# Splitting the next graph's odd samples behind the gate arithmetic instead of ahead of it

**Profile.** One profiled execution on the slowest core, in us unless ns is written; L12 is line 12 of the kernel. 1 busy time (PEld: TensorE's weight loads), 2 busy tenths in 40 slices (PEclk: granted clock), 3 DMA queues, 4 the chain that ended last, 5 costly groups with the idle time before them and its releaser, 6 DMA issues.

```text
span 671.4 us, 12977 instructions
## 1 busy us (share of the span) xinstructions
PE 619.4 (92%) x3784; PEld 525.9 (78%) x3784; DVE 495.6 (74%) x2028; ACT 418.4 (62%) x824; POOL 339.7 (51%) x255
## 2 busy tenths in 40 slices
PE   3799898889999999999999999999999987989893
PEld 2679677677979797979797979797979766778772
DVE  6958889888888888888888888888878754433331
ACT  4544546385858585858585858585858556656661
POOL 2200314045848484748484848584858445443554
PEclk9898999999999999999999999999999999999998
DMA  8237231537474747565756575747465587676543
GB/s 305 88 93 247 79 124 51 172 106 203 100 183 125 184 126 183 127 175 134 178 132 175 135 179 130 184 125 181 129 174 157 110 221 166 149 162 144 125 97 50
DMA packets 102710, 99.14 MB, mean 148 GB/s; under 512 B 9056, under 2 KB 80480, under 8 KB 102368
## 3 DMA queue, kind: packets, MB, share of 16 engines
q1 hardware_dynamic: 80048, 81.39, 39.3%
q0 software_dynamic: 22592, 16.92, 16.6%
HBM read 73.97 MB, written 26.21 MB: 149 GB/s over the span
## 4 chain that ended last, share of the span: by engine, by line
PE 78%; DVE 8%; issue 4%; DMA 3%; ACT 3%; POOL 1%; SPq 1%; POOLq 0%; another core or an unknown queue 0%; DVEq 0%; ACTq 0%
PE Y L570 10%; PE C L502 8%; PE C L503 7%; PE C L504 7%; PE G L680 7%; PE G L502 5%; PE G L504 5%; PE G L503 5%; PE G L570 3%; PE H L545 2%; PE H L546 2%; PE H L547 2%; PE Y L578 2%; PE H L513 2%; PE M L508 2%
## 5 line engine op out<-in xcount | busy, mean ns | idle before, releaser
L951 POOL DMA_INDIRECT out<-y_t,xt x132 | 212.6, 1610 | 190.5 <-DMA out<-y_t,xt 117.2
L966 POOL DMA_INDIRECT routed<-row,at_u x112 | 118.5, 1058 | 121.3 <-DVE at_u L1154 88.7
L502 PE MATMUL C<-cv_h,w_hi 128*128 128x256 f32 (+1 forms) x432 | 131.4, 304 | 3.3 <-ACT tz L852 1.4
L503 PE MATMUL C<-cv_l,w_hi 128*128 128x256 f32 (+1 forms) x432 | 124.7, 289 | 0.0
L504 PE MATMUL C<-cv_h,w_lo 128*128 128x256 f32 (+1 forms) x432 | 124.4, 288 | 0.0
L502 PEld LDWEIGHTS C<-cv_h,w_hi 128*128 128x128 f32 x432 | 82.9, 192 | 6.3 <-issue 3.1
L503 PEld LDWEIGHTS C<-cv_l,w_hi 128*128 128x128 f32 x432 | 82.8, 192 | 1.4
L504 PEld LDWEIGHTS C<-cv_h,w_lo 128*128 128x128 f32 x432 | 82.8, 192 | 0.7
L570 PE MATMUL Y<-ge,w_t 128*128 128x256 f32 x228 | 60.9, 389 | 4.3 <-issue 1.3
L680 PE MATMUL G<-ex,msg_t 128*128 128x512 f32 x128 | 58.9, 603 | 0.3 <-ACT gh L873 0.3
L570 PEld LDWEIGHTS Y<-ge,w_t 128*128 128x128 f32 x228 | 38.8, 189 | 22.0 <-issue 18.4
(11 more groups left out here) (250 smaller groups left out, 1623.3 us busy)
## 6 DMA issues: line engine op xcount, KB each, us to landing
w_t<-w_all SPq DMA_DIRECT2D x66, 256.0 KB
adj<-adj_t SPq DMA_DIRECT2D x16, 1024.0 KB
xt<-routed SPq DMA_DIRECT2D x66, 144.0 KB, 2.4
w_t<-w_all SPq DMA_DIRECT2D x66, 136.0 KB
x_ln<-x SPq DMA_DIRECT2D x16, 256.0 KB, 6.4
x_res<-x SPq DMA_DIRECT2D x16, 256.0 KB
wd<-w_all SPq DMA_DIRECT2D x16, 256.0 KB
out<-x SPq DMA_DIRECT2D x15, 256.0 KB
```

Source lines behind the costliest of these rows:

```text
L502: pe.matmul(psum, hi(w), rhs_h, start=start, stop=False)
L503: pe.matmul(psum, hi(w), rhs_l, start=False, stop=False)
L951: nc.gpsimd.indirect_dma_start(out=out, out_offset=bass.IndirectOffsetOnAxis(ap=xt[j][:, t, R_ID:R_ID + 1].bitcast(U32), axis=0), in_=y_t[ ...
L966: nc.gpsimd.indirect_dma_start(out=routed, out_offset=bass.IndirectOffsetOnAxis(ap=at_u[:, n:n + 1], axis=0), in_=row[:, n // TOP, :], in_ ...
```

**Old kernel.**

| | before |
|---|---|
| median of 3 runs | 672.93 us |
| the profiled execution, its own time | 673.18 us |
| its span in the profile | 671.4 us |
| TensorE matmul (PE) busy | 619.4 us (92%) |
| VectorE (DVE) busy | 495.6 us (74%) |
| ScalarE (ACT) busy | 418.4 us (62%) |
| GpSimd (POOL) busy | 339.7 us (51%) |
| TensorE's share of the chain that ended last | 78% |
| VectorE's share of that chain | 8% |
| TensorE matmul busy from 78 to 106 us (28 us, graph 2) | 25.55 us |

**Reference program.**

```python
def reference(x, adj, ...):              # x (16, 512, 128), adj (16, 512, 512)
    xn = layernorm(x)
    h = relu(bn1(conv1(xn)))             # 1 tap
    x_conv = relu(bn2(conv2(h)) + xn)    # 17 taps
    s = xn @ w_se.T + b_se
    A = exp(-dist(s, s)) * adj
    x_nmp = A @ relu(xn @ w_msg.T + b_msg)
    gi = concat(x_conv, x_nmp) @ w_ih.T + b_ih
    gh = xn @ w_hh.T + b_hh
    r, z = sigmoid(gi_r + gh_r), sigmoid(gi_z + gh_z)
    n = tanh(gi_n + r * gh_n)
    x = x + (1 - z) * n + z * xn
    xm = layernorm(layernorm(x)) * gamma + beta
    w = softmax of the 2 largest of xm @ Wr + br
    return x + sum_e w[e] * (gelu(xm @ W1[e] + b1[e]) @ W2[e] + b2[e])
```

**Change tried.** VectorE's split of the next graph's odd samples, `first(g + 1)`, moves from before the gate's addition `tr + C2` to behind the subtraction that ends `gr`. TensorE's wait for gate_step before `conv_sum` is dropped: the wait for odd_split now stands behind that addition in VectorE's order.

```diff
@@ TensorE, iteration
                 pe.wait_ge(odd_split, g + 1)
-                if tail:
-                    pe.wait_ge(gate_step, 2 * d + 2)
                 conv_sum(0, 5)
                 if tail:
                     pe.wait_ge(gru_step, 3 * d + 3)
@@ VectorE, iteration
                 nc.vector.scalar_tensor_tensor(out=gr[:], in0=tz[:], scalar=1.0, in1=xlT[:], op0=ALU.add,
                                                op1=ALU.mult).then_inc(gru_step, 1)
-                if more:
-                    first(g + 1)
                 dve.wait_ge(pe_n, g + 1)
                 dve.wait_ge(gate_step, 2 * g + 1)
                 nc.vector.tensor_tensor(tr[:], tr[:], C2[:], ALU.add).then_inc(gate_step, 1)
@@
                 dve.wait_ge(gru_step, 3 * g + 2)
                 nc.vector.tensor_tensor(gr[:], gr[:], tz[:], ALU.subtract).then_inc(gru_step, 1)
+                if more:
+                    first(g + 1)
                 tile_weigh(3)
                 if more:
                     differences(g + 1)
```

**Outcome.** New time over old: 1.0132, so slower.

The changed kernel takes 681.07 us (median of 4 runs, 679.64 to 682.51), the kernel before 672.72 us (4 runs, 669.43 to 673.18). It is 8.35 us slower by the medians, and the ratio is 1.0132, with a 95% interval of 1.0107 to 1.0157. The profiled execution of the changed kernel took 677.4 us, less than any of the four timed ones, and has a span of 675.6 us, 4.2 us over that of before. So the trace shows where time goes, but less of it than the medians.

A forecast was written before the change was run, and what follows sets the result against it. The bound was taken to differ by phase, with TensorE gapless between graphs 5 and 13. Late 2.2 to 3.3 us plus early 2 to 4.4 us gave 4.2 to 7.7 us; taken at its lower part, 677.5 us, range 674.3 to 681.

The forecast's parts named there:

- The direction: Whole kernel: the change gives nothing back and makes it slower, chance 84%; within 0.2% 12%, faster by over 0.2% 4%.
- the place where the delay arises: TensorE's convolution start: the split, moved behind the subtraction into gr, ends after TensorE wants to start.
- The late term: Some 11 boundaries where TensorE has no gap: the late split delays the convolution 0.2 to 0.3 us each, 2.2 to 3.3 us.
- The early term: First four boundaries: a TensorE stall of about 2.6 us, partly absorbed, costs 0.5 to 1.1 us each, 2 to 4.4 us.
- VectorE's own lateness: Early graphs: VectorE's own chain also gets the split's 0.76 us, and later matmuls wait for it.
- The sum: Late and early costs together: 4.2 to 7.7 us, likeliest at the lower part because stall estimates tend to be partly absorbed.

**Why the prediction was wrong.**

**The direction, and the place where the delay arises, were right.** The prediction said that nothing would be given back, because the dropped wait was long over and VectorE already idled ahead of `tr + C2`, and that the split, moved behind the subtraction into gr, would come too late for TensorE. The trace shows that: VectorE's idle time there grew from 0.97 to 1.82 us, and 7.5 us of TensorE's idle time end with the low half of a split. With the wait put back and the split left in its new place, the kernel took 681.27 us and TensorE still waited 2.27 and 2.28 us in graphs 2 and 3.

**The late term was sized right.** It was put at 0.2 to 0.3 us for each of 11 boundaries, 2.2 to 3.3 us. Measured: graphs 5 to 14 take 0.22 us more on average (33.84 against 33.62), 2.24 us together, and graph 15 0.36 us.

**The early term was mis-sized, and that is the step that failed.** It was put at 0.5 to 1.1 us for each of four boundaries, on the ground that TensorE's idle time would absorb part of a 2.6 us stall. The stall was seen rightly: TensorE stood for 2.27 us, and against the gate arithmetic the convolution of graph 2 started 2.58 us later. But it falls on two graphs, not four, and costs 2.45 and 1.70 us there in the trace of the changed kernel, and 2.92 to 2.95 and 2.04 to 2.13 us in two other traces, of the kernel with the split moved early only and of the one with the wait put back. In graph 2 nearly nothing was absorbed: the result of `conv_sum` came 2.53 us later, and the graph took 2.45 us more. Of the idle time counted on there, 0.64 us was itself TensorE's wait for this result, on its way through ScalarE, and so no room for a delay of it. In graph 3 the result came 3.35 us later and half of that was absorbed behind it.

TensorE's own rows of graph 2 add up as well: 2.27 us of stall, 1.4 us more for fifteen matmuls at a granted clock of 0.50, 1.2 us less idle time behind them. The 1.4 us is not the price of the clock, though, because the result came 5.41 us after the first matmul there, and 5.46 us after it in the kernel before, at a recorded clock of 1.00. In graph 3 the two times are 5.45 and 4.64 us, a difference in which the clock may have a part; the traces do not separate it.

**The part of VectorE's own lateness stays unsettled.** The prediction named VectorE's extra 0.76 us as what later matmuls would wait for. In graph 2 of the changed kernel the distance operands are ready at 84.91 us and TensorE reaches them at 88.54, so that lateness has 3.6 us of room. But it isn't harmless in general: with 0.7 us of VectorE work added at that place, and the split where it was, the kernel took 680.76 us against 675.02, and graphs 2 and 3 took 0.82 and 2.04 us more. TensorE's results reached ScalarE late there. The 2.04 us in graph 3 are as much as the moved split cost there, without any wait of TensorE for a split.

**The sum was then taken at its lower part.** The terms gave 4.2 to 7.7 us, and the forecast took 4.6, "as estimates of stalls tend to be partly absorbed", with no row for it. In the trace of the changed kernel graphs 1 to 4 together cost 2.80 us, inside the early term of 2 to 4.4 us, but only because graph 4 gave 1.28 us back; in the two other traces they cost 5.03 and 5.20 us, above it. With 2.6 us for graphs 5 to 15 that makes 7.6 to 7.8 us, the upper end of the sum or just over it. The measured 681.07 us lies 0.07 us above the range.

**The main cause** is the new place of the split at the early boundaries. In graphs 2 and 3 it is done some 2.2 us later than TensorE could first use it, TensorE waits 2.27 and 2.28 us for it, and the chain of graph 2 then runs through the gate arithmetic, the split and `conv_sum` in a row: about 5 of 8.35 us. With the split moved in the early graphs alone the kernel was slower by 0.65% (0.27% to 1.03%), with graphs 2 and 3 at 31.13 and 31.29 us; with it moved in the late ones alone by 0.13% (-0.17% to 0.43%), with those graphs at 28.18 and 29.19 us. About 2.6 us are waits of 0.2 to 0.3 us in the late graphs, by the trace; the timing of the split moved late cannot tell them from zero. That the early cost comes by TensorE's wait, and by nothing else that the new place changes, is read from the trace and not shown by an experiment.

**What stays open.** The price of the clock by itself: with nine matmuls put into the idle time the result of `conv_sum` came no earlier (5.92 us after its first matmul, against 5.41 with the half clock and 5.46 in the kernel before), and the kernel took 683.81 us. Why two kernels in which TensorE does not wait for the split also lose time in graphs 2 or 3: with VectorE work alone added they took 29.03 and 31.29 us, with the split placed ahead of the tanh 30.91 and 29.52 us, against 28.21 and 29.25 before. In both, the result of `conv_sum` reached ScalarE late after its last recorded matmul (2.42 and 3.15 us, and 3.01 and 1.57 us, where it was 1.75 and 0.97 us before). And the difference in the ratio: 1.0132 for the changed kernel, 1.0093 (1.0060 to 1.0126), measured at another time beside its own runs of the kernel before, for the kernel that differs only by the restored wait.

**What to carry to other kernels.**

Idle time of an engine is no room for a stall where it is itself a wait for the result of the delayed work: follow the chain from the late operand to the end of the stage before discounting anything. A low granted clock behind a stall is not yet a price: compare the time from the first matmul to the first use of the result in both kernels (5.46 and 5.41 us here). Before an instruction is moved in an in-order engine's list, look also at whom the instructions that it passes release: two instructions of together 0.7 us ahead of one small weighing cost 0.7 us in every graph.

**What the runs showed of the hardware that was not expected.**

TensorE's recorded starts can run ahead of its results. In graph 2 of the kernel before, the last matmul of `conv_sum` is recorded at 82.63 us, and ScalarE, idle for 0.79 us, takes the result at 84.38, 1.75 us later; in the late graphs it is 0.32 us, and in graph 2 of the changed kernel, with the granted clock at 0.50 for the first half of `conv_sum`, it is 0.32 us too:

```profile
84.38 0.57 ACT L852 ACTIVATE tz<-C,dv 128x256 f32<-128x256 f32 x1 [0.79 <-PE C L504]
```

In graph 4 of the kernel before it is 3.64 us (140.95 to 144.59), with the granted clock shown as 1.00. So where a consumer idles behind "remote" or "issue", the start of the consumer is the safer clock for a matmul's end than the matmul's own row.
